# Attention of a two-layer network: one stream over all heads, with the first pass ordered by query tile

**Profile.** The page is one execution under the profiler, slowest core; times in us unless marked ns, Lnnn a source line. Parts: engine busy times, 40 slices in busy tenths (PEclk is TensorE's granted clock), DMA queues, the critical chain, the costliest instruction groups (busy, mean ns, idle before and its releaser), DMA issues. The chain is left out here.

```text
span 2327.0 us, 36742 instructions
## 1 busy us (share of the span) xinstructions
PE 1925.6 (83%) x12990; PEld 1023.9 (44%) x12991; DVE 1590.7 (68%) x3908; ACT 1003.5 (43%) x1905; POOL 530.5 (23%) x576
## 2 busy tenths in 40 slices
PE   0999778999999999999999427958758788999985
PEld 0565412333333333333332115635458456888843
DVE  7985687878787878787870299447553795444456
ACT  3564301666666666666668301225413344222200
POOL 1432320000000000000000132011056785666600
PEclk9999856999999999999999758979979899999998
DMA  2476577020201111110100454200032633555575
GB/s 88 154 240 213 167 245 246 1 71 14 62 22 53 31 40 44 32 52 26 59 2 10 135 172 145 82 1 1 1 132 99 224 124 118 167 167 168 171 270 199
DMA packets 169012, 247.10 MB, mean 106 GB/s; under 512 B 18402, under 2 KB 140130, under 8 KB 167170
## 3 DMA queue, kind: packets, MB, share of 16 engines
q1 hardware_dynamic: 137250, 171.20, 23.6%
q0 software_dynamic: 18912, 60.97, 7.0%
q10 hardware_dynamic: 12672, 12.58, 1.6%
HBM read 120.30 MB, written 124.01 MB: 105 GB/s over the span
## 5 line engine op out<-in xcount | busy, mean ns | idle before, releaser
L960 ACT ACTIVATE c_prob<-c_pst 128x512 f32<-128x512 f32 (+1 forms) x1152 | 585.9, 578 | 432.0 <-PE c_pst L915 225.4
L989 DVE TENSOR_REDUCE c_mx<-c_pf 128x1 f32<-128x512 f32 x768 | 498.8, 684 | 45.0 <-PE c_pf L890 43.1
L890 PE MATMUL c_pf<-c_ka,c_qa 97*128 97x512 bf16 (+3 forms) x1280 | 444.5, 375 | 66.8 <-DMA c_ka<-s_kbias 26.0
L915 PE MATMUL c_pst<-c_qa,c_ka 100*128 100x512 bf16 (+3 forms) x1280 | 418.4, 352 | 15.1 <-ACT c_prob L960 5.4
L931 PE MATMUL c_po<-c_prob,c_vh 128*32 128x512 f32 (+3 forms) x2560 | 290.1, 539 | 0.0
L986 DVE CUSTOM_DVE_ANT_0 c_spare<-c_pf,c_cut 128x128 f32<-128x128 f32 (+3 forms) x512 | 240.9, 484 | 67.5 <-PE c_pf L890 67.1
L890 PEld LDWEIGHTS c_pf<-c_ka,c_qa 97*128 97x128 bf16 x1280 | 124.1, 98 | 312.9 <-DVE c_mx L989 166.2
L915 PEld LDWEIGHTS c_pst<-c_qa,c_ka 100*128 100x128 bf16 x1280 | 123.3, 98 | 284.8 <-ACT c_prob L960 207.4
L875 POOL DMA_DIRECT2D s_att<-c_att x8 | 4.3, 536 | 929.1 <-DVE c_att L1023 929.1
L1666 POOL DMA_INDIRECT s_parts<-x_yr,x_tags x144 | 139.4, 968 | 87.2 <-DVE x_yr L2344 64.4
L2232 PE MATMUL x_ps<-x_gu,x_xs 128*128 x576 | 137.2, 382 | 0.0
(11 more groups left out here) (334 smaller groups left out, 3008.1 us busy)
## 6 DMA issues: line engine op xcount, KB each, us to landing
s_slots<-c_zero POOLq DMA_DIRECT2D x6, 3264.0 KB, 12.6
x_xr<-s_slots SPq DMA_DIRECT2D x72, 272.0 KB, 2.8
x_rows<-s_parts SPq DMA_DIRECT2D x8, 2048.0 KB, 8.9
c_qa<-s_qs SPq DMA_DIRECT2D x32, 384.0 KB
c_ka<-s_ks SPq DMA_DIRECT2D x32, 384.0 KB
s_vs<-b_va SPq DMA_DIRECT2D x32, 256.0 KB, 3.7
c_vh<-s_vs SPq DMA_DIRECT2D x8, 1024.0 KB, 13.6
s_qs<-b_parts SPq DMA_DIRECT2D x16, 384.0 KB, 2.8
```

The lines of the kernel that those rows point to most:

```text
L890: nc.tensor.matmul(pf[:, i % NF, 0:kn], qa[0:R0, s, hh, qt * P:(qt + 1) * P], ka[0:R0, s, hh, k0:k0 + kn], start=True, stop=True).then_inc ...
L915: mm = nc.tensor.matmul(pst[:, u % NS, at:at + qn], ka[0:R1, s, hh, kt * P:(kt + 1) * P], qa[0:R1, s, hh, qb * QB + q0:qb * QB + q0 + qn], ...
L960: nc.scalar.activation(prob[:, g % NP, hh, 0:w], pst[:, u % NS, 0:w], ACT.Exp).then_inc(exp_ok, 1)
L989: nc.vector.tensor_reduce(mx[:, fh, qt, part:part + 1], pf[:, a % NF, 0:kn], AX.X, ALU.max).then_inc(max_ok, 1)
```

**Timings so far.**

- median of 3 runs: 2324.09 us (2322.38 to 2327.24)
- the profiled execution: 2328.67 us, span 2327.0 us
- TensorE (PE) busy: 1925.6 us, 83% of the span
- VectorE (DVE) busy: 1590.7 us, 68%
- ScalarE (ACT) busy: 1003.5 us, 43%
- first matmul of the first pass: 299.4 us after the start
- first and last score matmul: 391.2 and 1303.2 us

**Computes.**

```python
Q, K, V = relu(x @ Wq + bq), relu(x @ Wk + bk), relu(x @ Wv + bv)
scores = einsum('bqhd,bkhd->bhqk', Qh, Kh) / sqrt(dh)
scores = where(key_mask == 0, NEG, scores)
scores = where(tril == 0, NEG, scores)
attn = softmax(scores, axis=-1) * query_mask
out = einsum('bhqk,bkhd->bqhd', attn, Vh)
```

**Patch.** The first pass goes over query tiles in the outer loop and heads in the inner one. Maxima, split, turn and extra rows are done for 512 queries at a time, four times a set. All eight sets form a single list of steps: the first pass leads the second by 0.21 of a set at the start, and by 0.52 of a set at most. The sets 0 and 1 are both loaded at the start, set n + 2 when the values of set n are done. In the code, a set is `n`, and a block of 512 queries is `qb`.

```diff
-    for hh in range(HQ):
-        for qt in range(KT):
+    for qt in range(KT):
+        for hh in range(HQ):
             for i, k0 in enumerate(range(0, (qt + 1) * P, W1)):
                 first.append((hh, qt, k0, min(W1, (qt + 1) * P - k0), i))
...
-    FROM, TO = 2, NG - 3
     cost1 = [f[3] + 64 for f in first]
     width = [sum(p[2] for p in g[1]) + 64 for g in groups]
...
+    done_at = [max(i for i, f in enumerate(first) if f[1] // 4 == qb) for qb in range(NB)]
+    def lead(s):
+        return min(0.52, 0.21 + 0.6 * s)
+
+    def plan():
+        steps, done, spent, passed, waiting = [], 0, 0.0, 0.0, []
+
+        def first_steps(due):
+            nonlocal done, spent
+            while done < NQ * N1 and spent + cost1[done % N1] / sum(cost1) / 2 <= due:
+                m, i = divmod(done, N1)
+                steps.append(("first", m, i, 0))
+                spent += cost1[i] / sum(cost1)
+                done += 1
+                if i in done_at:
+                    steps.append(("max", m, done_at.index(i), 0))
+                    waiting.append((len(steps), m, done_at.index(i)))
+
+        for j in range(NQ * NG + LAG + 1):
+            n, g = divmod(j, NG)
             for hh in range(HQ):
...
+                if n < NQ:
+                    first_steps(passed + lead(passed))
+                if waiting and (len(steps) >= waiting[0][0] + 6 or n == NQ):
+                    _, m, qb = waiting.pop(0)
+                    steps.append(("rows", m, qb, 0))
+                if n < NQ:
+                    steps.append(("score", n, g, hh))
+                    passed += width[g] / sum(width) / HQ
+            if LAG <= j < NQ * NG + LAG:
+                vn, vg = divmod(j - LAG, NG)
+                steps.append(("values", vn, vg, 0))
+                if vg in last:
+                    steps.append(("take", vn, last.index(vg), 0))
+            if j >= LAG + 1:
+                tn, tg = divmod(j - LAG - 1, NG)
+                if tg in last:
+                    steps.append(("turn", tn, last.index(tg), 0))
...
-    prologue = [("first", i, 0) for i in range(N1)] + [("max", 0, 0), ("rows", 0, 0)]
+    steps = plan()
...
-    msp = sb("c_msp", [P, HQ, 3, KT], BF16)
-    mT = sb("c_mT", [6 * KT, 2, P], BF16)
+    msp = sb("c_msp", [P, HQ, 3, 4], BF16)
+    mT = sb("c_mT", [12 * HQ, P], BF16)
...
+            def rows(m, qb):
+
+                sp.wait_ge(mtake_ok, m * NB + qb + 1)
                 for hh in range(HQ):
...
+                    sp.dma_start(qa[R0:R1, m % 2, hh, qb * QB:(qb + 1) * QB].rearrange("c (t n) -> c t n", n=P),
+                                 mT[12 * hh:12 * hh + 12, :]).then_inc(rows_in, 16)
...
             load(0, 0)
...
+            load(1, 1)
+            for kind, n, a, hh in steps:
+                if kind == "rows":
+                    rows(n, a)
+                elif kind == "values" and a == NG - 1 and n + 2 < NQ:
+
+                    sp.wait_ge(values_ok, (n + 1) * NG)
+                    load(n + 2, n % 2)
...
+                elif kind == "rows":
+                    pe.wait_ge(split_ok, n * NB + a + 1)
+
+                    wait(pe, att_ok, turns)
+                    nc.tensor.transpose(pmb[0:12 * HQ, 0:P], msp[:].rearrange("p h c t -> p (h c t)"), idb[:]).then_inc(mturn_ok, 1)
+                    rows += 1
+                elif kind == "score":
+                    qb, pieces = groups[a]
+                    if hh == 0 and (a == 0 or groups[a - 1][0] != qb):
+                        pe.wait_ge(rows_in, (n * NB + qb + 1) * 64)
```

More of the change, by code:

```diff
@@ L710, in attention @@
     assert NG % NP == 0
-    FROM, TO = 2, NG - 3
     cost1 = [f[3] + 64 for f in first]
     width = [sum(p[2] for p in g[1]) + 64 for g in groups]
-    def plan(with_first):
-        steps, done, spent, passed = [], 0, 0, 0
-        for g in range(NG):
-            for hh in range(HQ):
[L719 to L738, removed]
@@ new lines, in attention @@
+    done_at = [max(i for i, f in enumerate(first) if f[1] // 4 == qb) for qb in range(NB)]
[15 more added lines that the diff above has]
+            n, g = divmod(j, NG)
+            for hh in range(HQ):
+                if n < NQ:
[15 more added lines that the diff above has]
+                    steps.append(("turn", tn, last.index(tg), 0))
+        assert done == NQ * N1 and not waiting
@@ L765, in attention @@
     pm = ps("c_pm", [P, QB])
-    qk_in = [sem(f"c_qk_in{h}") for h in range(HQ)]
+    qk_in = [[sem(f"c_qk_in{i}_{h}") for h in range(HQ)] for i in range(2)]
     v_in = [sem(f"c_v_in{i}") for i in range(2)]
@@ L794, in attention @@
     pmb = pm[:].bitcast(BF16)
[L796 to L803, removed]
     with nc.Block() as block:
@@ L811, in load @@
                     h = m * HQ + hh
-                    sp.dma_start(qa[0:6 * D, s, hh, :], qs_dram[bass.ds(h * (6 * D), 6 * D)]).then_inc(qk_in[hh], 16)
-                    sp.dma_start(ka[0:6 * D, s, hh, :], ks_dram[bass.ds(h * (6 * D), 6 * D)]).then_inc(qk_in[hh], 16)
+                    sp.dma_start(qa[0:6 * D, s, hh, :], qs_dram[bass.ds(h * (6 * D), 6 * D)]).then_inc(qk_in[s][hh], 16)
+                    sp.dma_start(ka[0:6 * D, s, hh, :], ks_dram[bass.ds(h * (6 * D), 6 * D)]).then_inc(qk_in[s][hh], 16)
                     sp.dma_start(ka[6 * D:6 * D + 1, s, hh, :],
-                                 kbias_dram[bass.ds(m * HQ + hh, 1)]).then_inc(qk_in[hh], 16)
+                                 kbias_dram[bass.ds(m * HQ + hh, 1)]).then_inc(qk_in[s][hh], 16)
                 sp.dma_start(vh[:, s], vs_dram[bass.ds(m, 1)][0]).then_inc(v_in[s], 16)
-            def rows(m, s):
-                sp.wait_ge(mtake_ok, m + 1)
+            def rows(m, qb):
+                sp.wait_ge(mtake_ok, m * NB + qb + 1)
                 for hh in range(HQ):
-                    r = (hh % 2) * 3 * KT
-                    sp.dma_start(qa[R0:R1, s, hh, :].rearrange("c (t n) -> c t n", n=P),
-                                 mT[r:r + 3 * KT, hh // 2, :]).then_inc(rows_in, 16)
+                    sp.dma_start(qa[R0:R1, m % 2, hh, qb * QB:(qb + 1) * QB].rearrange("c (t n) -> c t n", n=P),
+                                 mT[12 * hh:12 * hh + 12, :]).then_inc(rows_in, 16)
             for n in range(NQ):
@@ L882, in _ @@
             pe.wait_ge(const_v, 2)
[L884 to L943, removed]
@@ L945, in _ @@
-            run(None, 0, 0, 0, prologue, 0)
-            quads(pe, lambda n, s, steps, turn: run(n, beside(n, steps), s, 1 - s, steps, turn))
+            turns = rows = 0
+            for kind, n, a, hh in steps:
+                s = n % 2
+                if kind == "first":
+                    fh, qt, k0, kn, _ = first[a]
+                    i = n * N1 + a
+                    if qt == 0:
+                        pe.wait_ge(qk_in[s][fh], n // 2 * 48 + 48)
+                    wait(pe, max_ok, i - (NF - 1))
+                    nc.tensor.matmul(pf[:, i % NF, 0:kn], qa[0:R0, s, fh, qt * P:(qt + 1) * P], ka[0:R0, s, fh, k0:k0 + kn],
+                                     start=True, stop=True).then_inc(first_ok, 1)
+                elif kind == "rows":
[7 more added lines that the diff above has]
+                        pe.wait_ge(rows_in, (n * NB + qb + 1) * 64)
+                    u = (n * NG + a) * HQ + hh
+                    wait(pe, exp_ok, u - (NS - 1))
+                    for kt, q0, qn, at in pieces:
+                        diag = kt >= 4 * qb
+                        mm = nc.tensor.matmul(pst[:, u % NS, at:at + qn], ka[0:R1, s, hh, kt * P:(kt + 1) * P],
+                                              qa[0:R1, s, hh, qb * QB + q0:qb * QB + q0 + qn],
+                                              start=True, stop=not diag)
+                        if diag:
+                            mm = nc.tensor.matmul(pst[:, u % NS, at:at + P], idb[:], negk[:], start=False, stop=True)
+                    mm.then_inc(score_ok, 1)
+                elif kind == "values":
+                    qb, pieces = groups[a]
+                    if a == 0:
+                        pe.wait_ge(v_in[s], n // 2 * 16 + 16)
+                    if a == 0 or groups[a - 1][0] != qb:
+                        wait(pe, take_ok, n * NB + qb)
+                    pe.wait_ge(exp_ok, (n * NG + a + 1) * HQ)
+                    for kt, q0, qn, at in pieces:
+                        for h in range(HQ):
+                            mm = nc.tensor.matmul(po[HV * h:HV * h + HV, q0:q0 + qn], vh[:, s, kt, h, :],
+                                                  prob[:, a % NP, h, at:at + qn], start=(kt == 0),
+                                                  stop=(a in last and kt == pieces[-1][0]),
+                                                  tile_position=(0, HV * h))
+                    mm.then_inc(values_ok, 1)
+                elif kind == "turn":
+                    pe.wait_ge(take_ok, n * NB + (a + 1))
+                    wait(pe, att_ok, turns)
+                    wait(pe, mtake_ok, rows)
+                    for t in range(4):
```

(107 more changed lines are left out.)

**Effect.** Slower: a run takes 1.0% more time than it did.

The changed kernel took 2350.27 us (median of 8 runs, 2345.72 to 2361.16) against 2327.16 us: a ratio of 1.0103, 95% interval 1.0086 to 1.0119. It is slower by 1%, where a gain was forecast.

The account below looks back on a forecast made before the run. VectorE was taken to be busy through the prologue, TensorE to limit the seven mixed sets. Prologue 44 - moved first pass 19 - catching-up 6 - chains 12 + seams 10 = 17 us less: 2307 us, range 2280 to 2328.

Parts of the forecast that it names:

- what the catching-up costs: While the lead grows from 0.21 to 0.52, VectorE needs about 142 us a set against 117; perhaps 6 us lost.
- the prediction's price: A first pass inside the stream costs TensorE about 117 - 93 = 24 us a set.
- The shorter prologue: Ahead of the scores, 0.21 of a first pass replaces a whole one; first scores some 45 us after the start, 44 saved.
- Fewer seams: Between sets: fewer seams and evenly spread steps give back perhaps 10 us.
- the added chains: 24 more, shorter maxima chains, TensorE waiting in order for perhaps 0.5 us each: 12 us lost.
- The reverse that was named as the strongest: TensorE waits out each of 32 maxima chains and the shared bank's turn: 48 us instead of 12, 2343 us; slower 0.14.
- First-pass work in the stream at 24 us a set: 0.79 of a first pass moves into the TensorE-bound stream, at 24 us each: 19 us lost.
- The 93 us of the prediction: Time of the last set, without a first pass beside it, set against 117 us for a mixed set.

**Why the prediction was wrong.**

It forecast a gain of 17 us (2307 us); the change cost 23 us.

**The main cause is the short lead that grows beside the scores.** The first pass started 0.21 of a set ahead and had to catch up to 0.52 while the first set's scores ran. With a lead of 0.52 from the start, and nothing else changed but that extra rows may be sent between first-pass steps (worth a microsecond or two by an estimate from the traces, and not run alone), the ratio to the kernel before fell from 1.0103 to 0.9997. The first score came 17.6 us later, but the first set, from its first score to its store, took 127.7 us instead of 169.1, so it ended 23.8 us sooner: as much as the change had cost. Three things make the catching-up dear. The rows of the second and the third block came due so soon after their maxima that scores waited for them, 3.2 and 5.4 us, and with the 20 MB zero fill moved behind the first set the whole kernel took 17 us less. VectorE had too much to do: with the reductions of the first set cut to 128 keys on top of that, another 21 us went. And behind the waits TensorE's clock fell: its mean was 0.91 over the 169 us, against 0.98 with the full lead, which is up to 12 us (an estimate, (0.98 - 0.91) x 169), as far as TensorE was the limit. How the three share the loss isn't shown; they overlap.

**The step that failed: what the catching-up costs.** While the lead grows, first-pass steps come 1.6 times as densely; the prediction worked out that VectorE then needs 142 us a set against 117, and put half a set at that rate at "perhaps 6 us". It was mis-sized twice. By its own rates it should have said (142 - 117) x 0.52 = 13 us. And it took VectorE to work without a gap in the stream. VectorE does so only ahead of the scores; beside them TensorE's steps go in a fixed order, so that one score that waits for rows stops the first pass on both engines. VectorE was busy 133 of the first set's 169 us. Measured, the first set took 48.6 us longer. Of this 0.31 x 24 = 7 us is the first pass that was moved into it, at the prediction's price, which leaves 41 us where 6 stood.

**The shorter prologue was right.** Forecast: 44 us, with the first score 45 us after the first matmul, since the first extra rows are issued behind two sets of loads; measured: 53 us, from 91.8 to 38.8. VectorE was busy 19.5 us in it, where 19 were forecast. TensorE waited 10.4 us for the first rows, and 5.2 us with the fill moved, when the DMA engines were all but idle as the rows went out (share 0.02 from 325 to 330 us). So half of that wait came with the fill; the other half is the way of the rows themselves, which the changed kernel turns only right ahead of the first score, 10 us after their maxima were ready. The forecast used the DMA engines' traffic for the first block of rows only, and not for the next ones, which waited 3.2 and 5.4 us. The Trainium skill ("DMA: Bandwidth & Descriptors", section "Queues, rings and completion order") says that each DMA engine takes turns between its queues, a packet at a time. No run here shows the turns themselves; the traces show that the 3 KB transfers took some 8 us beside the fill, and 4.5 us with the fill moved and the loads done.

**Fewer seams were to balance the added chains.** The prediction charged 12 us for 24 more maxima chains, 0.5 us of TensorE each, and gave back 10 for fewer seams between sets. Measured: the six sets 2 to 7 took 17.8 us longer, 121.1 us a set on average against 118.2. The reverse that was named as the strongest (each of 32 chains waited out, about 2 us each) has the right place but not the right count: once a set TensorE waited 2.0 us for the bank that the turn of maxima shares with the turn of output blocks, where the one stands right ahead of the other, and 0.9 us for the chain. With the extra rows sent 12 steps behind the maxima instead of 6, these sets took 119.5 us and the whole 13 to 18 us less. But with the full lead alone they took 119.5 us as well, with the 2.0 us wait still there. So the wait is not all of it. What differs between a set of 119.8 us and one of 122.4 us in the changed kernel is the granted clock, 0.99 and 0.96. The same order of steps can keep the clock or lose it from one execution to the next: with the full lead alone, ten runs took from 2315 us at a mean clock of 0.927 to 2340 us at 0.917. So a difference of a few us in these sets, read from one profiled execution, may be the clock's and not the order's; what decides it stays open.

**First-pass work in the stream at 24 us a set** has no single price. The last set, now with 0.48 of a first pass beside it, took 7.3 us longer, 15 us per first pass. But by the stores of the kernel before a set with a whole first pass beside it took 118.2 us and the last, without one, 88.2: 30 us. (The 93 us of the prediction was a window that began ahead of the last set.) If both hold, the first half of a first pass goes beside the scores cheaply, and the rest costs more than 24 us a pass.

**Of the idea itself** this remains: with a lead of 0.52 from the start, the zero fill moved behind the first set and the extra rows sent 12 steps behind the maxima, the kernel took 2313.84 us, ratio 0.9943 (0.9925 to 0.9961), a gain near the size that was forecast.

**What to carry to other kernels.**

A shorter prologue is worth only what the pipeline behind it does not give back: look at the first period after the start, not only at the time of its first instruction. Where a producer must run ahead, let it gain its full lead before the consumer starts, when it has its engine to itself; caught up beside the consumer, the same work cost 41 us more in the first period here and saved 18 ahead of it. A small transfer on the path needs a margin for the bulk traffic that happens to run then, or the bulk has to move. And compare periods of one kernel, and several executions, before a difference of 2% is put down to the order of the steps.

**What the runs showed of the hardware that was not expected.**

A wait of little more than a microsecond was followed by half clock in one set and not in another. In the changed kernel's set from 868 us, TensorE waited 1.33 us for a bank of the first pass, with smaller waits just ahead; the clock then fell to 0.50 for some 3 us, though TensorE was busy again. The timeline of TensorE, at the same step of the set before and in this one, then windows of 1 us in this one (the granted clock is the third number from the right):

```profile
797.17 0.41 PE L897 MATMUL c_pf<-c_ka,c_qa 97*128 97x128 bf16 x2 [1.32 <-DVE c_mx L977]
...
918.14 0.40 PE L897 MATMUL c_pf<-c_ka,c_qa 97*128 97x128 bf16 x2 [1.33 <-DVE c_mx L977]
```

```profile
917.00:918.00 1.00, 0.00 (x0) 0.00 (x0) 0.90 (x7) 0.05 (x1) 0.00 (x0) 1.00 0.00 0
918.00:919.00 1.00, 0.86 (x8) 0.43 (x11) 1.00 (x9) 0.00 (x0) 0.00 (x0) 1.00 0.00 0
919.00:920.00 1.00, 1.00 (x9) 0.11 (x8) 0.16 (x3) 0.60 (x1) 0.00 (x0) 0.62 0.00 0
920.00:921.00 1.00, 1.00 (x6) 0.28 (x3) 0.00 (x0) 0.00 (x0) 0.00 (x0) 0.50 0.02 3
...
922.00:923.00 1.00, 1.00 (x5) 0.48 (x4) 0.60 (x3) 0.85 (x2) 0.00 (x0) 0.68 0.03 6
```

The set before, with the same waits (4.2, 2.0, 2.0 and 0.9 us in all), kept a clock of 1.00 there, from 797 to 805 us, and was 2.6 us shorter in all: the same order of steps and the same wait lost the clock in one set and not in the other. The Trainium skill ("TensorE: Matmul & The Clock Gate", section "A second HAM failure mode: psum-queue depth-cycling") tells of a kernel in which short idle times between groups of matmuls bring the clock down and up again. The trace agrees, with a mean clock of 0.96 in this set against 1.00 in sets 2 to 7 of the kernel before.
